# Cross-attention on one core: half of the x transposes moved from TensorE to block loads and VectorE

## The chip, the core and the metric

The kernel runs on one NeuronCore of a Trainium2 chip. The core has TensorE for matrix products (PE in the rows, its weight loads PEld), VectorE (DVE), ScalarE (ACT), GpSimd (POOL), and SyncE (SP), which here only issues transfers. Transfers run on 16 DMA engines; SP and ACT each have a queue of their own in front of them (q1 is SP's, q10 is ACT's). The metric is the time on the device in microseconds, lower is better.

## What is computed

There are 32 batches. Each has an `x` and a `ctx` (called y in the kernel) of 128 channels by 1024 positions, fp32. Two layers of channel attention follow each other; cut to what matters:

```
# layer 0, per batch, 8 heads of 16 channels
attn = softmax(q^T k * scale)            # over channels of a head, 16 x 16
x1   = x + proj_p2r(v_y attn) + y + proj_r2p(v_x attn')
# layer 1: q, k from y, v from x1
scores = q k^T / sqrt(128);  out = softmax(scores) v
o   = Wo out + bo + x1
res = (o - mean(o)) * rsqrt(var(o) + 1e-5) * gn_w + gn_b     # mean over the batch's whole 128 x 1024
```

All attention is between channels, so every score comes from the Gram matrices of x and y over the 1024 positions, and the whole of both layers folds into two 128x128 matrices per batch, P and Q, with `o = P x + Q y + shift`.

## The kernel before

The batches are worked on in pairs, two pairs to one turn `h` of a loop, `u` = 0 or 1 names the pair and `b` = 0 or 1 the batch in it; batch `4h + 2u + b` lives in slot `2u + b` of each buffer. One **step** `(h, u)` does three things at once: the *front* of pair `(h, u)` (transposes and Gram matrices), the *middle* of the pair before it (scores, softmax, P and Q), and the *back* of pair `(h-1, u)` (`o = P x + Q y` from split operands, statistics, normalisation, store). Fourteen steps, from `(1, 0)` to `(7, 1)`, are of this full kind. Each engine's order is written out by hand in its own `step` function, and semaphores tie them together. Steps `(0, 0)` and `(0, 1)` fill the pipeline, two shorter ones at `h = 8` drain it.

The Gram product wants both operands with positions on the partitions, `t[slot]` (128 x 8 chunks x 257: 128 columns of x, 128 of y, and one of ones). How they are made:

- **x** is loaded once to `raw[slot][:, 0, :]` by SP (`load_x`, L212). TensorE transposes it in eight 128x128 pieces (`x_transpose`, L316) into the two PSUM banks `tpx`, half a batch each, and ACT copies each half to `t` (`xt_out`, L563). In a full step batch b=0 is transposed at the step's start and batch b=1 at two later places between Gram chunks.
- **y** is loaded twice: to `raw[slot][:, 1, :]` (`load_y`, L215) and in four block transfers to `y_blocks[slot]` (`load_blocks`, L221), laid out so that 32x32 block transposes on VectorE (`y_transpose`, L783) give the same as a full transpose. The source of a block transfer is 32 channels by 4 column ranges by 256 elements, its destination 128 partitions by 256 elements.

`raw` is needed in any case: ACT rounds it to `xy_hi` (`split_high`, L631) and POOL makes the remainder `xy_lo` (L1013) for the back. `gram_chunks` (L359) multiplies t with itself, two passes for each chunk, eight chunks to a batch; `m_products` and `pq_products` (L455 to L469) make P and Q; `out_half` (L379 to L384) is the back on TensorE; `normalise` and `store` (L652, L658) the back on ACT. SP refills a slot of `raw` and `y_blocks` in `refill_slot` as soon as the step that read it lets go of it, so loads are asked for almost a full turn of the loop (two steps) ahead of their use.

The first batches (h = 0) are transposed by TensorE alone, x and y.

Of the kernel before, what the change touches and what calls it, by code (L numbers as in the profile page):

```python
# [25 lines left out]
def cross_attention_pair_kernel(nc, x, y, weights, vectors, quad_rows, consts, out):  # L26
# [13 lines left out]
    with ctx:  # L40
        def sb(name, shape, dt=f32):
            return ctx.enter_context(nc.sbuf_tensor(name, shape, dt))
# [4 lines left out]
        def sem(name):  # L47
            return ctx.enter_context(nc.semaphore(name))
# [23 lines left out]
        mask6 = sb("mask6", [C, 6, W32])  # L72
        raw = [sb(f"raw{n}", [C, 2, N]) for n in range(4)]
        y_blocks = [sb(f"y_blocks{n}", [C, QUADS, N // QUADS]) for n in range(4)]
        xy_hi = [sb(f"xy_hi{n}", [C, 2, N], f32r) for n in range(4)]
        xy_lo = [sb(f"xy_lo{n}", [C, 2, N], f32r) for n in range(4)]

# [50 lines left out]
        x_in = [sem(f"x_in{n}") for n in range(4)]  # L128
        y_in = [sem(f"y_in{n}") for n in range(4)]
        blocks_in = [sem(f"blocks_in{n}") for n in range(4)]  # L130
        x_half_in = [sem(f"x_half_in{n}") for n in range(2)]
        y_half_in = [sem(f"y_half_in{n}") for n in range(2)]
        stored = [sem(f"stored{n}") for n in range(4)]
# [1 line left out]
        attn_zero = sem("attn_zero")  # L135
        warm_set = sem("warm_set")
        ones_set = sem("ones_set")
        x_transposed = sem("x_transposed")
        y_early_done = sem("y_early_done")
        xt_ready = sem("xt_ready")  # L140
        yt_ready = sem("yt_ready")
        gram_done = sem("gram_done")
        gram_ready = sem("gram_ready")
# [66 lines left out]
        def _(sp):  # L210
# [31 lines left out]
            def refill_slot(h, u, b, first):  # L242
                n = 4 * h + 2 * u + b
                sp.wait_ge(split_hi, 2 * n + 2)
                sp.wait_ge(split_lo, 2 * n + 2)
                sp.wait_ge(x_transposed, 2 * n + 2)
                load_x(h + 1, 2 * u + b)
                if first:
                    sp.wait_ge(y_early_done, 2 * n + 2)
                    load_y(h + 1, 2 * u + b)  # L250
                    if u == 1:
                        load_blocks(h + 1, 2 * u + b)
                else:
# [37 lines left out]
        def _(pe):  # L291
# [12 lines left out]
            pe.wait_ge(consts_in, 16)  # L304
            pe.wait_ge(ones_set, TB)

            def x_transpose(h, u, b, i):

                slot = 2 * u + b
                n = 2 * (4 * h + slot) + i  # L310
                if i == 0:
                    pe.wait_ge(x_in[slot], 16 * (h + 1))
                pe.wait_ge(xt_ready, n - 1)
                chunks = raw[slot][:, 0, :].rearrange("c (r m) -> c m r", m=CH)
                for c in range(HC):
                    mm = pe.transpose(tpx[i][:, c, :], chunks[:, HC * i + c], ident)  # L316
                mm.then_inc(x_transposed, 1)

            def x_transpose_early(n, i):

                if n == 0:
                    pe.wait_ge(x_half_in[i], 16)
                elif i == 0:
                    pe.wait_ge(x_in[n], 16)
                if n > 0:
                    pe.wait_ge(xt_ready, 2 * n - 1 + i)
# [3 lines left out]
                mm.then_inc(x_transposed, 1)  # L330

            def y_transpose_early(n, i):

# [12 lines left out]
            def gram_chunks(h, u, b, begin, end):  # L346

                slot = 2 * u + b
                n = 4 * h + slot
                if begin == 0 and end == CH:  # L350
                    pe.wait_ge(xt_ready, 2 * n + 2)
                    pe.wait_ge(yt_ready, 2 * n + 2)
                elif begin % HC == 0:
                    pe.wait_ge(xt_ready, 2 * n + begin // HC + 1)
# [118 lines left out]
            def step(h, u, front, middle, back):  # L473
# [31 lines left out]
                    pq_products(p - 1)  # L505
                    gram_chunks(h, u, 1, 6, 8)
                elif front:
                    x_transpose(h, u, 0, 0)
                    x_transpose(h, u, 0, 1)
# [45 lines left out]
        def _(act):  # L555
            def xt_out(h, u, b, i):

                slot = 2 * u + b
                n = 4 * h + slot
                act.wait_ge(x_transposed, 2 * n + i + 1)  # L560
                if i == 0 and not (isinstance(n, int) and n < TB):
                    act.wait_ge(gram_done, n - TB + 1)
                act.activation(t[slot][:, HC * i:HC * (i + 1), 0:C], tpx[i][:, :, :], ACT.Copy)\  # L563
                    .then_inc(xt_ready, 1)

            def keys_times_sums(p):

# [24 lines left out]
            def exponent(p):  # L592
                act.wait_ge(shifted, p + 1)
                act.activation(probs[:, :, :], sc[:, :, :], ACT.Exp).then_inc(exp_ready, 1)
# [65 lines left out]
            def step(h, u, front, middle, back):  # L660
                p = 2 * h + u
                if front and not middle:
                    xt_out(h, u, 0, 0)
# [10 lines left out]
                elif front and not back:  # L674
# [2 lines left out]
                    u12_out(p - 1)  # L677
                    split_high(h, u, 0, 0, back)
                    exponent(p - 1)
                    gram_out(p, 0)  # L680
                    xt_out(h, u, 1, 0)
                    xt_out(h, u, 1, 1)
                    z_out(p - 1)
                    split_high(h, u, 0, 1, back)
                    split_high(h, u, 1, 0, back)
                    pq_high(p - 1, 1 - u)
                    gram_out(p, 1)
# [2 lines left out]
                elif front:  # L690
# [39 lines left out]
            steps(act, step)  # L730


        @block.vector
        def _(dve):
# [38 lines left out]
            def y_transpose(h, u, b, i):  # L773

                slot = 2 * u + b
                n = 4 * h + slot
                if i == 0:
                    dve.wait_ge(blocks_in[slot], 16 * QUADS * h)
                    if not (isinstance(n, int) and n < TB):
                        dve.wait_ge(gram_done, n - TB + 1)  # L780
                blocks = y_blocks[slot][:, :, :].rearrange("p i (c m) -> p m i c", c=W32)
                dst = t[slot][:, HC * i:HC * (i + 1), C:2 * C].rearrange("p m (i c) -> p m i c", c=W32)
                dve.transpose(dst, blocks[:, HC * i:HC * (i + 1)]).then_inc(yt_ready, 1)  # L783

            def pq_low(p, parity):
                dve.wait_ge(pqhi_ready, p + 1)
# [142 lines left out]
            def step(h, u, front, middle, back):  # L929
# [17 lines left out]
                    pq_low(p - 1, 1 - u)  # L947
                elif front:
                    y_transpose(h, u, 0, 0)
                    u3_out(p - 1)  # L950
                    y_transpose(h, u, 0, 1)
                    half_stats(h - 1, u, 0, 0)
# [123 lines left out]
```

## Time and profile before

| | |
|---|---|
| runs | 351.82 us median of 3 (349.54 to 351.96) |
| the profiled execution's own time | 351.63 us |
| its span, first to last instruction | 349.7 us |
| TensorE busy | 335.8 us (96%) |
| ScalarE busy | 251.5 us (72%) |
| VectorE busy | 230.7 us (66%) |
| GpSimd busy | 188.9 us (54%) |
| moved by DMA | 66.39 MB, mean 190 GB/s |
| one full step | 20.2 us |

The profiled execution took 351.63 us, 1.9 us more than its span, and stands 0.2 us under the median of the runs. "Busy" is the time in which an engine executes; for transfers, the share is a mean over the 16 DMA engines, so 0.25 means the equivalent of four of them. A step's length is read from the start of its first x transpose to that of the next step, 157.2 to 177.4 us in the rows used below.

### The profile page before, as it was taken

To read this page: it belongs to the slowest core of one execution; us is meant where nothing else is said; L and a number is where in the kernel's file an instruction comes from. 1 tells how busy PE (TensorE), PEld (TensorE's weight loads), DVE (VectorE), ACT (ScalarE), POOL (GpSimd) and SP (SyncE) were. 2 spreads that over 40 slices of the span, in tenths; PEclk is the share of its full clock that TensorE was granted. 3 is DMA by queue.
4 is the path that set the end of the run, shared out by engine and by line. 5 is a ranking of instruction groups with operands and counts; after the bars stand their busy time and mean duration, and the time that the engine had idled before them with its cause. 6 is when DMAs were issued, how large, how long until landed. Compare 5 with 4: busy or idle time off the path is not lost.

```text
span 349.7 us, 8291 instructions
## 1 busy us (share of the span) xinstructions
PE 335.8 (96%) x2678; PEld 281.5 (80%) x2678; DVE 230.7 (66%) x649; ACT 251.5 (72%) x410; POOL 188.9 (54%) x277
## 2 busy tenths in 40 slices
PE   6999999999999999999999999999999999999980
PEld 3788888797888889788888979888887988887760
DVE  2365694848668494866759485675948576692864
ACT  2546787778778787778878777887878787786332
POOL 0673892754819184572919467390937639092010
PEclk9899999999999999999999999999999999999995
DMA  7937566566575746556585656648575661203014
GB/s 232 382 119 243 178 201 186 205 214 236 179 275 180 274 148 219 201 189 255 180 275 177 247 174 192 254 146 272 180 221 185 199 242 49 120 0 122 0 43 200
DMA packets 29643, 66.39 MB, mean 190 GB/s; under 512 B 2368, under 2 KB 16960, under 8 KB 29632
## 3 DMA queue, kind: packets, MB, share of 16 engines
q1 hardware_dynamic: 25600, 51.57, 45.6%
q10 hardware_dynamic: 4032, 14.68, 10.7%
q8 instruction: 6, 0.10, 0.1%
q14 instruction: 5, 0.04, 0.0%
HBM read 49.47 MB, written 16.78 MB: 189 GB/s over the span
## 4 chain that ended last, share of the span: by engine, by line
PE 92%; DVE 3%; issue 2%; DMA 1%; ACT 1%; SPq 0%; POOLq 0%; POOL 0%
PE gacc L359 33%; PE oacc L379 9%; PE oacc L384 8%; PE oacc L380 8%; PE tpx L316 7%; PE mid L469 4%; PE mid L403 4%; PE mid L446 4%; PE mid L455 2%; PE mid L406 2%; PE mid L456 2%; DMA raw<-in_ctx 1%; PE mid L458 1%; PE mid L457 1%; PE mid L416 1%
## 5 line engine op out<-in xcount | busy, mean ns | idle before, releaser
L1013 POOL TENSOR_TENSOR xy_lo<-raw,xy_hi 128x256 fp32r<-128x256 f32 x256 | 177.8, 733 | 128.3 <-ACT xy_hi L631 128.3
L359 PE MATMUL gacc<-t 128*128 128x257 f32 x512 | 126.2, 389 | 0.8 <-ACT t L563 0.8
L359 PEld LDWEIGHTS gacc<-t 128*128 128x128 f32 x512 | 93.4, 192 | 14.8 <-issue 2.6
L631 ACT ACTIVATE xy_hi<-raw 128x1024 fp32r<-128x1024 f32 x64 | 67.1, 1051 | 0.0
L783 DVE STREAM_TRANSPOSE t<-y_blocks 128x512 f32<-128x512 f32 x56 | 64.5, 1152 | 0.0
L379 PE MATMUL oacc<-xy_hi,pq_hi 128*128 128x512 f32 x124 | 51.9, 419 | 0.4 <-ACT pq_hi L610 0.2
L380 PE MATMUL oacc<-xy_lo,pq_hi 128*128 128x512 f32 x124 | 48.9, 395 | 0.0
L563 ACT ACTIVATE t<-tpx 128x512 f32<-128x512 f32 x64 | 38.0, 597 | 9.3 <-PE tpx L329 8.4
L638 ACT ACTIVATE res<-oacc 128x512 f32<-128x512 f32 x60 | 35.7, 595 | 11.6 <-PE oacc L384 9.9
L794 DVE BATCH_NORM_STATS2 hstat<-res 128x6 f32<-128x512 f32 x60 | 39.4, 676 | 6.2 <-ACT res L638 6.2
L384 PE MATMUL oacc<-xy_hi,pq_lo 128*128 128x512 f32 x124 | 39.0, 395 | 0.0
L787 DVE TENSOR_TENSOR pq_lo<-mid,pq_hi 128x512 fp32r<-128x512 f32 x16 | 11.1, 691 | 41.5 <-ACT pq_hi L610 41.5
L652 ACT ACTIVATE res<-res,nbias,nscale 128x1024 f32<-128x1024 f32 x29 | 35.9, 1236 | 0.5
L316 PEld LDWEIGHTS tpx<-cst,raw 128*128 128x128 f32 x224 | 31.4, 190 | 2.8
L316 PE MATMUL tpx<-cst,raw 128*128 128x128 f32 x224 | 31.6, 274 | 0.0
L619 ACT ACTIVATE gram<-gacc 128x257 f32<-128x257 f32 x32 | 12.3, 386 | 23.8 <-PE gacc L359 23.8
L379 PEld LDWEIGHTS oacc<-xy_hi,pq_hi 128*128 128x128 f32 x124 | 23.3, 188 | 7.1 <-issue 1.1
L384 PEld LDWEIGHTS oacc<-xy_hi,pq_lo 128*128 128x128 f32 x124 | 23.3, 188 | 5.6
L380 PEld LDWEIGHTS oacc<-xy_lo,pq_hi 128*128 128x128 f32 x124 | 23.4, 188 | 4.1
L1020 POOL TENSOR_TENSOR rstd<-var,cst 128x2 f32<-128x2 f32 (+1 forms) x17 | 11.5, 674 | 27.8 <-DVE var L834 26.3
L872 DVE SCALAR_TENSOR_TENSOR u<-wt,gram,mid 128x128 f32<-128x128 f32 x32 | 9.7, 345 | 24.0 <-PE mid L406 24.0
L903 DVE TENSOR_TENSOR attn<-mid,sinv 32x192 f32<-32x192 f32 x64 | 22.5, 351 | 0.7
(116 smaller groups left out, 427.3 us busy)
## 6 DMA issues: line engine op xcount, KB each, us to landing
raw<-in_x SPq DMA_DIRECT2D x31, 512.0 KB, 7.8
raw<-in_ctx SPq DMA_DIRECT2D x31, 512.0 KB, 9.4
y_blocks<-in_ctx SPq DMA_DIRECT2D x112, 128.0 KB
out<-res ACTq DMA_DIRECT2D x28, 512.0 KB, 6.4
out<-res SPq DMA_DIRECT2D x4, 512.0 KB, 2.6
wt<-in_weights SPq DMA_DIRECT2D x1, 896.0 KB, 6.8
raw<-in_x SPq DMA_DIRECT2D x2, 256.0 KB, 4.1
raw<-in_ctx SPq DMA_DIRECT2D x2, 256.0 KB, 5.2
```

Of the source, the lines that this page charges most:

```text
L316: mm = pe.transpose(tpx[i][:, c, :], chunks[:, HC * i + c], ident)
L359: mm = pe.matmul(gacc[:, 0:2 * C + 1], t[slot][:, c, C:2 * C], t[slot][:, c, :], start=(c == 0), stop=(c == CH - 1))
L379: pe.matmul(bank[:, :], whi, xy_hi[slot][:, s, cols], start=(s == 0), stop=False)
L380: pe.matmul(bank[:, :], whi, xy_lo[slot][:, s, cols], start=False, stop=False)
L384: mm = pe.matmul(bank[:, :], pq_lo[u][:, b, s, :], xy_hi[slot][:, s, cols], start=False, stop=(s == 1))
L563: act.activation(t[slot][:, HC * i:HC * (i + 1), 0:C], tpx[i][:, :, :], ACT.Copy)\
L631: act.activation(xy_hi[slot][:, s, :], raw[slot][:, s, :], ACT.Copy).then_inc(split_hi, 1)
L638: act.activation(res[2 * u + b][:, half * HALF:(half + 1) * HALF], oacc[half][:, :], ACT.Copy)\
L652: act.activation(res[2 * u + b][:, :], res[2 * u + b][:, :], ACT.Identity, bias=nbias[:, b:b + 1], scale=nscale[:, b:b + 1]).then_inc(norm ...
L783: dve.transpose(dst, blocks[:, HC * i:HC * (i + 1)]).then_inc(yt_ready, 1)
L794: dve.bn_stats(hstat[:, b, half, :], res[2 * u + b][:, half * HALF:(half + 1) * HALF])\
L1013: piece = pool.tensor_tensor(xy_lo[slot][:, s, cols], raw[slot][:, s, cols], xy_hi[slot][:, s, cols].bitcast(f32), ALU.subtract)
```

## The change

For each pair's second batch (b=1) of the turns h = 1 to 7, x takes y's way into `t`: ACT's queue loads it in four block transfers into one of two new buffers `x_blocks` (`load_x_quarter`, spread over ACT's step, one step ahead of use), and VectorE transposes it in two instructions (its new `x_transpose`). TensorE's `x_transpose` and ACT's `xt_out` are left with b=0 there. `raw` still gets x of every batch. The semaphores `x_transposed` and `xt_ready` are split by b. On VectorE the two `y_transpose` of b=1 move to later places.

```diff
+        x_blocks = [sb(f"x_blocks{n}", [C, QUADS, N // QUADS]) for n in range(2)]
...
-                sp.wait_ge(x_transposed, 2 * n + 2)
+                if first or b == 0:
+                    sp.wait_ge(x_transposed[b], 2 * (2 * h + u) + 2)
...
                     out_half(h - 1, u, 1, 1)
-                    x_transpose(h, u, 1, 0)
                     gram_chunks(h, u, 0, 0, 3)
                     z_operands(p - 1)
                     gram_chunks(h, u, 0, 3, 4)
                     z_products(p - 1)
                     gram_chunks(h, u, 0, 4, 8)
-                    x_transpose(h, u, 1, 1)
                     group_moments(p - 2)
...
+            def load_x_quarter(h, u, i, refill):
+
+                if refill:
+                    batch, slot = (4 * h + 3, 1) if u == 0 else (4 * h + 5, 0)
+                    if i == 0 and not (isinstance(h, int) and h == 0):
+                        act.wait_ge(xt_ready[1], 2 * (2 * h + u))
+                    blocks = x[batch].rearrange("(i c) (a m) -> i a c m", c=W32, a=QUADS)
+                    act.dma_start(x_blocks[slot][:, i, :], blocks[i]).then_inc(x_blocks_in[slot], 16)
...
                     exponent(p - 1)
+                    load_x_quarter(h, u, 0, refill)
                     out_to_sbuf(h - 1, u, 1, 0)
                     split_high(h, u, 0, 1, back)
                     out_to_sbuf(h - 1, u, 1, 1)
-                    xt_out(h, u, 1, 0)
+                    load_x_quarter(h, u, 1, refill)
                     split_high(h, u, 1, 0, back)
                     z_out(p - 1)
+                    load_x_quarter(h, u, 2, refill)
                     gram_out(p, 0)
-                    xt_out(h, u, 1, 1)
                     split_high(h, u, 1, 1, back)
+                    load_x_quarter(h, u, 3, refill)
...
+            def x_transpose(h, u, i):
+
+                n = 4 * h + 2 * u + 1
+                if i == 0:
+                    dve.wait_ge(x_blocks_in[u], 16 * QUADS * h)
+                    dve.wait_ge(gram_done, n - TB + 1)
+                blocks = x_blocks[u][:, :, :].rearrange("p i (c m) -> p m i c", c=W32)
+                dst = t[2 * u + 1][:, HC * i:HC * (i + 1), 0:C].rearrange("p m (i c) -> p m i c", c=W32)
+                dve.transpose(dst, blocks[:, HC * i:HC * (i + 1)]).then_inc(xt_ready[1], 1)
...
                     y_transpose(h, u, 0, 0)
+                    x_transpose(h, u, 0)
                     u3_out(p - 1)
                     y_transpose(h, u, 0, 1)
+                    x_transpose(h, u, 1)
                     half_stats(h - 1, u, 0, 0)
                     shift_scores(p - 1)
                     half_stats(h - 1, u, 0, 1)
                     softmax_out(p - 1)
-                    y_transpose(h, u, 1, 0)
                     half_stats(h - 1, u, 1, 0)
                     half_stats(h - 1, u, 1, 1)
                     half_moments(p - 2)
                     partition_moments(p - 2, u)
-                    y_transpose(h, u, 1, 1)
+                    y_transpose(h, u, 1, 0)
                     variance(p - 2, u)
                     n12_out(p - 1)
                     n3_out(p - 1)
                     c_out(p - 1, 1 - u)
+                    y_transpose(h, u, 1, 1)
                     pq_low(p - 1, 1 - u)
```

The start of a full step on VectorE, from the transpose of the first half of y to the statistics of the back. Before:

```order
L783 STREAM_TRANSPOSE t<-y_blocks 128x4x128
L870 REGISTER_ALU
L872 SCALAR_TENSOR_TENSOR u<-wt,gram,mid 128x128 x2
L783 STREAM_TRANSPOSE t<-y_blocks 128x4x128
L793 ISA
L794 BN_STATS hstat<-res 128x6
```

The same place after the change:

```order
L807 STREAM_TRANSPOSE t<-y_blocks 128x4x128
L814 REGISTER_ALU
L817 STREAM_TRANSPOSE t<-x_blocks 128x4x128
L904 REGISTER_ALU
L906 SCALAR_TENSOR_TENSOR u<-wt,gram,mid 128x128 x2
L807 STREAM_TRANSPOSE t<-y_blocks 128x4x128
L817 STREAM_TRANSPOSE t<-x_blocks 128x4x128
L827 ISA
L828 BN_STATS hstat<-res 128x6
```

Two transposes from `x_blocks` stand there now, the first ahead of `u3_out` (writing `u`), the second ahead of the first statistics.

The middle of a full step on ScalarE, from the exponential (`mid<-mid`) to the third rounding of `raw`. Before:

```order
L594 ACTIVATE mid<-mid 128x192
L635 ISA
L638 ACTIVATE res<-oacc 128x512
L631 ACTIVATE xy_hi<-raw 128x1024
L635 REGISTER_ALU
L638 ACTIVATE res<-oacc 128x512
L560 ISA
L563 ACTIVATE t<-tpx 128x4x128
L630 REGISTER_ALU
L631 ACTIVATE xy_hi<-raw 128x1024
```

The same place after the change:

```order
L594 ACTIVATE mid<-mid 128x192
L667 ISA
L667 DMA x_blocks<-in_x 128x1x256
L635 ISA
L638 ACTIVATE res<-oacc 128x512
L631 ACTIVATE xy_hi<-raw 128x1024
L635 REGISTER_ALU
L638 ACTIVATE res<-oacc 128x512
L667 ISA
L667 DMA x_blocks<-in_x 128x1x256
L630 ISA
L631 ACTIVATE xy_hi<-raw 128x1024
```

Two of the step's four block transfers (`x_blocks<-in_x`) stand in this stretch, and one copy `t<-tpx` is gone. The other two stand behind the copy of z and behind the last `xy_hi`.

## Rows read from the trace of the kernel before

**Rows 1.** Busy time of each engine over two steps; columns are named.
```profile
core 0: us, PE busy (x) PEld busy (x) DVE busy (x) ACT busy (x) POOL busy (x), PEclk, DMA share, GB/s
157.00:197.00 40.00, 39.98 (x328) 33.91 (x327) 27.61 (x76) 31.85 (x52) 23.52 (x34) 1.00 0.63 211
```

**Rows 2.** The page's chain that ended last: share of the span by engine, by line.
```profile
PE 92%; DVE 3%; issue 2%; DMA 1%; ACT 1%; SPq 0%; POOLq 0%; POOL 0%
PE gacc L359 33%; PE oacc L379 9%; PE oacc L384 8%; PE oacc L380 8%; PE tpx L316 7%; PE mid L469 4%; PE mid L403 4%; PE mid L446 4%; PE mid L455 2%; PE mid L406 2%; PE mid L456 2%; DMA raw<-in_ctx 1%; PE mid L458 1%; PE mid L457 1%; PE mid L416 1%
```

**Rows 3.** Waits, 36 to 318 us: who for whom, us, times, longest.
```profile
POOL xy_lo L1013 <- ACT xy_hi L631: 109.6, 14, 8.3
DVE u L872 <- PE mid L406: 21.1, 14, 1.6
PEld gacc L359 <- issue: 2.4, 14, 0.2
```

**Rows 4.** DMA over one step, 157.2 to 177.4 us, in 40 slices, with queues.
```profile
DMA  9799999999522222222287993239993222222679
DMA packets 1988, 4.28 MB, mean 212 GB/s; under 512 B 130, under 2 KB 1213, under 8 KB 1988
q1 hardware_dynamic: 1737, 3.39, 50.7%
q10 hardware_dynamic: 251, 0.90, 12.8%
```

**Rows 5.** DMA, 194.6 to 196.2 us, only block transfers under way.
```profile
DMA packets 153, 0.15 MB, mean 95 GB/s; under 512 B 4, under 2 KB 153, under 8 KB 153
q1 hardware_dynamic: 153, 0.15, 27.3%
```

**Rows 6.** DMA, 163.0 to 165.0 us, only 4 KB rows under way.
```profile
DMA packets 55, 0.21 MB, mean 107 GB/s; under 512 B 3, under 2 KB 3, under 8 KB 55
q10 hardware_dynamic: 28, 0.11, 13.9%
q1 hardware_dynamic: 27, 0.10, 12.0%
```

**Rows 7.** DMA, 276 to 296 us, in 40 slices of 0.5 us.
```profile
DMA  8677999999999833322222679942222200000000
GB/s 127 131 145 309 356 281 301 375 336 379 410 401 434 344 139 127 131 96 92 98 98 96 152 276 406 262 98 96 92 104 98 92 25 25 8 0 0 0 0 0
```

**Rows 8.** Timeline of the last full step: start us, us, engine, line, operation.
```profile
308.11 1.11 DVE L783 STREAM_TRANSPOSE t<-y_blocks 128x512 f32<-128x512 f32 x1
311.29 1.15 DVE L783 STREAM_TRANSPOSE t<-y_blocks 128x512 f32<-128x512 f32 x1
314.12 1.99 PE L359 MATMUL gacc<-t 128*128 128x257 f32 x8
316.83 1.91 PE L359 MATMUL gacc<-t 128*128 128x257 f32 x8
```

**Rows 9.** DMA, 168.2 to 169.4 us, block transfers beside rows on all engines.
```profile
DMA packets 169, 0.38 MB, mean 317 GB/s; under 512 B 13, under 2 KB 97, under 8 KB 169
```

**Rows 10.** Instructions on the tile y_blocks: duration ns min/median/max.
```profile
L221 SPq DMA_DIRECT2D y_blocks<-in_ctx x112: 532/564/5219, 9.4 to 282.4; - x112
L783 DVE STREAM_TRANSPOSE t<-y_blocks x56: 1109/1142/1222, 36.7 to 311.3; 128x512 f32<-128x512 f32 x56
```

**Rows 11.** Timeline of weight loads around the second batch's transposes.
```profile
165.64 0.64 PEld L316 LDWEIGHTS tpx<-cst,raw 128*128 128x128 f32 x4
166.20 1.61 PEld L359 LDWEIGHTS gacc<-t 128*128 128x128 f32 x8
...
170.59 0.63 PEld L316 LDWEIGHTS tpx<-cst,raw 128*128 128x128 f32 x4
171.14 0.30 PEld L391 LDWEIGHTS stat<-mom,cst 128*128 128x128 f32 x2
171.36 0.30 PEld L455 LDWEIGHTS mid<-z,wt 128*128 128x128 f32 x2
```

**Rows 12.** Timeline of ScalarE in the same stretch.
```profile
169.92 0.81 ACT L605 ACTIVATE z<-mid 64x768 f32<-64x768 f32 x1
```

More of the change, by code:

```diff
@@ L130, in cross_attention_pair_kernel @@
         blocks_in = [sem(f"blocks_in{n}") for n in range(4)]
+        x_blocks_in = [sem(f"x_blocks_in{n}") for n in range(2)]
         x_half_in = [sem(f"x_half_in{n}") for n in range(2)]
@@ L137, in cross_attention_pair_kernel @@
         ones_set = sem("ones_set")
-        x_transposed = sem("x_transposed")
+        x_transposed = [sem(f"x_transposed{n}") for n in range(2)]
         y_early_done = sem("y_early_done")
-        xt_ready = sem("xt_ready")
+        xt_ready = [sem(f"xt_ready{n}") for n in range(2)]
         yt_ready = sem("yt_ready")
@@ L305, in _ @@
             pe.wait_ge(ones_set, TB)
-            def x_transpose(h, u, b, i):
-                slot = 2 * u + b
-                n = 2 * (4 * h + slot) + i
+            def x_transpose(h, u, i):
+                p = 2 * h + u
                 if i == 0:
-                    pe.wait_ge(x_in[slot], 16 * (h + 1))
-                pe.wait_ge(xt_ready, n - 1)
-                chunks = raw[slot][:, 0, :].rearrange("c (r m) -> c m r", m=CH)
+                    pe.wait_ge(x_in[2 * u], 16 * (h + 1))
+                pe.wait_ge(xt_ready[0], 2 * p - 1 + i)
+                chunks = raw[2 * u][:, 0, :].rearrange("c (r m) -> c m r", m=CH)
                 for c in range(HC):
                     mm = pe.transpose(tpx[i][:, c, :], chunks[:, HC * i + c], ident)
-                mm.then_inc(x_transposed, 1)
+                mm.then_inc(x_transposed[0], 1)
             def x_transpose_early(n, i):
@@ L325, in x_transpose_early @@
                 if n > 0:
-                    pe.wait_ge(xt_ready, 2 * n - 1 + i)
+                    pe.wait_ge(xt_ready[(n - 1) % 2], 2 * ((n - 1) // 2) + 1 + i)
                 for c in range(HC):
@@ L329, in x_transpose_early @@
                     mm = pe.transpose(tpx[i][:, c, :], raw[n][:, 0, cols], ident)
-                mm.then_inc(x_transposed, 1)
+                mm.then_inc(x_transposed[n % 2], 1)
             def y_transpose_early(n, i):
@@ L350, in gram_chunks @@
                 if begin == 0 and end == CH:
-                    pe.wait_ge(xt_ready, 2 * n + 2)
+                    pe.wait_ge(xt_ready[b], 2 * (2 * h + u) + 2)
                     pe.wait_ge(yt_ready, 2 * n + 2)
                 elif begin % HC == 0:
-                    pe.wait_ge(xt_ready, 2 * n + begin // HC + 1)
+                    pe.wait_ge(xt_ready[b], 2 * (2 * h + u) + begin // HC + 1)
                     pe.wait_ge(yt_ready, 2 * n + begin // HC + 1)
@@ L507, in step @@
                 elif front:
-                    x_transpose(h, u, 0, 0)
-                    x_transpose(h, u, 0, 1)
+                    x_transpose(h, u, 0)
+                    x_transpose(h, u, 1)
                     u_products(p - 1)
@@ L559, in xt_out @@
                 n = 4 * h + slot
-                act.wait_ge(x_transposed, 2 * n + i + 1)
+                act.wait_ge(x_transposed[b], 2 * (2 * h + u) + i + 1)
                 if i == 0 and not (isinstance(n, int) and n < TB):
@@ L563, in xt_out @@
                 act.activation(t[slot][:, HC * i:HC * (i + 1), 0:C], tpx[i][:, :, :], ACT.Copy)\
-                    .then_inc(xt_ready, 1)
+                    .then_inc(xt_ready[b], 1)
             def keys_times_sums(p):
@@ L658, in store, with step @@
                 act.dma_start(out[q], res[2 * u + b][:, :]).then_inc(stored[2 * u + b], 16)
-            def step(h, u, front, middle, back):
+            def load_x_quarter(h, u, i, refill):
[5 more added lines that the diff above has]
+                    act.dma_start(x_blocks[slot][:, i, :], blocks[i]).then_inc(x_blocks_in[slot], 16)
+            def step(h, u, front, middle, back, refill=True):
                 p = 2 * h + u
@@ L679, in step @@
                     exponent(p - 1)
+                    load_x_quarter(h, u, 0, True)
                     gram_out(p, 0)
                     xt_out(h, u, 1, 0)
+                    load_x_quarter(h, u, 1, True)
                     xt_out(h, u, 1, 1)
                     z_out(p - 1)
+                    load_x_quarter(h, u, 2, True)
                     split_high(h, u, 0, 1, back)
+                    load_x_quarter(h, u, 3, True)
                     split_high(h, u, 1, 0, back)
@@ L728, in step @@
                     normalise_last(h - 1, u, 1, range(1))
-            steps(act, step)
+            last = PAIRS // 2 - 1
+            step(0, 0, True, False, False)
+            step(0, 1, True, True, False)
+            with act.Fori(1, last) as i:
+                step(i, 0, True, True, True)
+                step(i, 1, True, True, True)
+            step(last, 0, True, True, True)
+            step(last, 1, True, True, True, refill=False)
+            step(last + 1, 0, False, True, True)
+            step(last + 1, 1, False, False, True)
         @block.vector
@@ L783, in y_transpose, with x_transpose @@
                 dve.transpose(dst, blocks[:, HC * i:HC * (i + 1)]).then_inc(yt_ready, 1)
+            def x_transpose(h, u, i):
+                n = 4 * h + 2 * u + 1
[5 more added lines that the diff above has]
+                dve.transpose(dst, blocks[:, HC * i:HC * (i + 1)]).then_inc(xt_ready[1], 1)
             def pq_low(p, parity):
@@ L949, in step @@
                     y_transpose(h, u, 0, 0)
+                    x_transpose(h, u, 0)
                     u3_out(p - 1)
                     y_transpose(h, u, 0, 1)
+                    x_transpose(h, u, 1)
                     half_stats(h - 1, u, 0, 0)
```

## The prediction

> **What bounds the kernel now.** I read the busy time of each engine first. Over two steps TensorE is busy 39.98 of 40 us at a granted clock of 1.00, that is at the upper of its two levels, 2.4 GHz; VectorE has 27.6 us, ScalarE 31.9 us [rows 1]. The chain of what ended last agrees: 92% of it is TensorE, and 7% of the span is the x transposes, L316 [rows 2]. The list of waits has the check: in the full steps the others wait for each other or for TensorE, and what TensorE's side shows are fractions of a microsecond put down to issue, none of them to a DMA [rows 3]. So the kernel is bound by TensorE, and by these views anything taken off TensorE is a gain.
>
> The mean DMA share of 0.62 [rows 1] looks harmless. It is a mean over 16 engines, so I looked at it in slices. Within one step the share is either near full or in the digit 2, and never below [rows 4]. In a stretch with nothing but 1 KB packets, which are the block transfers of `y_blocks`, the share is 27.3%, and 27.3% of 16 is 4.4 engines [rows 5]. A limit in the issuing could give that picture too. But in a stretch with no blocks at all, only 4 KB rows of `raw` loads and of stores, the share is 13.9% + 12.0% = 25.9%, again about four engines [rows 6]: twelve engines have done their part of these rows, four are late with theirs, and they are late because the blocks lie on them. So a block transfer is spread over 4 engines, not 16, and always the same four. Those four are the hidden resource: in the step of rows 4 they never rest. They rest only after 292.5 us, when the last loads of the kernel are in [rows 7]. No one waits for them, since SP asks for data almost two steps ahead.
>
> The Trainium skill, "DMA: Bandwidth & Descriptors", section "Why a DMA increments its semaphore by 16 and not by 1", says that a transfer from SP or ACT runs on the largest k up to 16 that divides the slowest dimension of both sides, and on the lowest-numbered k engines. By that rule blocks with a slowest dimension of 4 go to four engines, and the new ones from ACT's queue to the same four. The trace agrees for SP's queue; no block transfer stands in ACT's queue before the change, so for that queue the trace shows nothing. By the rule the sum below comes out; without it, with the new blocks on engines of their own, the first rival does, 344 us.
>
> **What the four engines carry.** Blocks: 153 - 4 = 149 packets of 1 KB in 1.6 us [rows 5] is 93 per us, so one block transfer of 128 packets takes the four 1.38 us. A transfer of 4 KB rows gives each engine 8; 52 such rows in 2 us on four engines [rows 6] is 6.5 per engine and us, so 1.23 us. One step has 1213 - 130 = 1083 packets of 1 KB [rows 4], 11.6 us, and four `raw` loads and two stores, 7.4 us. Together 19.0 us of a step of 20.2 us. That is nearly full, and the about 1 us that remains is used to work off the backlog of the start, so the share stays at four engines.
>
> **The change, part by part.** Durations are those of the one profiled execution.
>
> *Removed from TensorE.* Two groups of four transposes each step. From the first weight load of a group to that of what follows is 0.56 us (165.64 to 166.20) and 0.55 us (170.59 to 171.14) [rows 11]: 1.11 us a step, 15.5 us over 14 steps. That is the gain if nothing else binds.
>
> *Moved to VectorE.* Two transposes of the shape of `y_transpose`, 1.14 us each [rows 10], 2.3 us a step on an engine that has 13.8 of 20 us busy [rows 1]: room enough in the sum. The first lies in the idle time that VectorE has ahead of `u3_out`, 21.1 us in 14 waits, 1.5 us each [rows 3]. The second lies ahead of the scores. Cost on the path: about nothing to 0.2 us. But queued behind them on VectorE are `u3_out`, for which TensorE's scores wait, and then the whole softmax; a transpose that waits for its blocks stops them all.
>
> *ScalarE.* It loses two copies and issues four block transfers. The trace has no such issue on ACT. SP's took 0.56 us in the middle, 5.2 us at worst, when its queue was full [rows 10]. ACT's queue holds at most two stores and four blocks, so I take 0.56 us; a part of it lies under the ACTIVATE that runs meanwhile. From below it is nothing. This eats into the gain where z is copied: z ends at 170.73 [rows 12], TensorE comes for it at 171.36 [rows 11], and 1.1 us earlier in the changed kernel, so up to 0.5 us of wait a step, 6 us in all.
>
> *Added to the four engines.* Fourteen batches of four blocks, 56 transfers of 1.38 us: 77 us. The work of the four rises from 19.0 to 24.5 us a step, above the 20.2 us (or 19.1 us) that TensorE needs. So the lead of the loads is used up within the first steps, and from there on a step takes as long as its transfers. The gain of TensorE and the 0.5 us at z then lie in the waits for data and count nothing.
>
> **The sum.** The last blocks of y landed at about 292.4 us [rows 7]. With no rest before, the four engines get to that point 77 us later, and two more stores (those of one step) fall ahead of it by then, 2.5 us: 372 us. In the trace these blocks were transposed at 308.1 us, 16 us after they were there; now VectorE transposes at once, 1.1 us, and TensorE's Gram chunks begin at 373.1 us where they began at 314.1 us [rows 8], 59 us later. The second transpose of y now stands behind the chain of n12, n3 and c on VectorE, I take 0.4 us for that. The rest of the kernel, 314.1 to 349.7 us, needs no loads but one `raw` row set, which is not late. Span 349.7 + 59.4 = 409 us, and with the 1.9 us around it 411 us. The profiled execution (351.63 us) and the median of the runs (351.82 us) are the same within 0.2 us, so this stands against both.
>
> Bounds of the unknown price: the same 128 KB moved at the pace of 4 KB rows would take 1.23 us, 69 us in all, 403 us; if the blocks lay only in stretches where all 16 engines work, 84 packets in 1.2 us [rows 9] is 1.8 us each, but that holds at most for the 17 of 40 slices with a digit of 7 or more [rows 4] and gives 0.43 x 1.8 + 0.57 x 1.38 = 1.57 us, 88 us in all, 422 us.
>
> **Rivals.**
>
> *The new blocks run on other engines than SP's* (faster, 10%). Nothing of before shows ACT's queue with blocks. If they take four other engines, those have about 7.4 us of rows and 5.5 us of blocks a step, far from full, and TensorE's 1.11 us a step come through: 351.6 - 15.5 = 336 us, with the 6 us at z and some 2 us on VectorE 344 us. It decides at one point: whether the four engines carry more than a step's length. Below 1 us of added work a step this rival would hold even on the same four.
>
> *ACT's issues block as SP's do* (slower still, 6%). If the rings on the four engines are full, an issue could take the 4 to 5 us that SP's longest take [rows 10], and ACT is in the path with z and the Gram copies. Some 2.5 us a step on top, 35 us: 447 us. Against it: six transfers at most in ACT's queue, of which stores use all engines.
>
> *The lead of the loads hides it* (no change, 4%). Data lay ready for 16 us at the end; an excess of up to about 1 us a step would vanish in that. The excess here is 4.3 us over 14 steps, 60 us, so it needs a block price of a quarter of mine. Then the gain on TensorE and the losses at z and on VectorE would about cancel, 350 us.
>
> **Chances and range.** Forecast 80%, other engines 10%, blocked issues 6%, hidden 4%. A measurement of this kernel tells about 1% from no change. Faster by over 1%: 0.10. Within 1%: 0.04. Slower by over 1%: 0.86. The range takes in both bounds, 403 and 422 us, and goes somewhat further: down to 396 us, as the lead may be larger for some loads than the one I read, up to 430 us, as TensorE now pauses some 5 us a step and may be granted 1.2 GHz after a pause, and ACT's issues may stall a little.
>
> **What the changed profile would show.** If I am right: a DMA share that never falls under 0.25 up to about 372 us and stays in the digit 2 much longer in each step; steps of about 25 us; TensorE busy about 80%, waiting for `t` behind VectorE's transposes, and those for DMA landings. TensorE's own work falls by about 15 us and VectorE's rises by 32 us, both without effect. If the other engines are used: digits of 4 or 5 where there were 2s, steps of 19 to 20 us. If issues block: block issues on ACT of microseconds. Wrong altogether would be steps near 20 us with the share still at four engines, for then the four had room that I don't see.

## The result, and the profile after

The changed kernel takes 422.59 us (median of 4 runs, 419.67 to 424.07), the kernel before 350.68 us in the same comparison. The ratio is 1.2045, 95% interval 1.1998 to 1.2092: a fifth slower. Forecast were 411 us and a range of 396 to 430 us. The profiled execution took 421.45 us with a span of 419.6 us. The runs of one kernel mostly agree within 1.5%; where they do not, as in e1 below, the fastest run is the one that is compared.

The page of the changed kernel: busy time by engine, the granted clock of TensorE and the DMA share in 40 slices, the queues, and the chain that ended last.

```profile
PE 345.8 (82%) x2566; PEld 285.4 (68%) x2566; DVE 257.0 (61%) x677; ACT 235.6 (56%) x382; POOL 188.6 (45%) x277
...
PEclk9999689998989899698998989799896997989997
DMA  8775537545654557545565557445474455630204
...
q1 hardware_dynamic: 25600, 51.57, 38.0%
q10 hardware_dynamic: 11424, 22.02, 14.3%
...
DMA 37%; PE 34%; SPq 15%; DVE 7%; issue 5%; ACT 1%; DVEq 0%; POOLq 0%; POOL 0%; ACTq 0%
DMA x_blocks<-in_x 28%; PE gacc L361 12%; SPq L223 12%; DMA y_blocks<-in_ctx 8%; PE oacc L381 5%; PE oacc L382 4%; PE oacc L386 4%; PE mid L448 3%; SPq L217 2%; DVE u L906 1%; DMA raw<-in_ctx 1%; PE mid L418 1%; DVE t L817 1%; DVE t L807 1%; DVE attn L937 1%
```

TensorE was 92% of the chain [rows 2] and is 34% now; transfers are 37%, and SP's issues, of which one of blocks now takes up to 8.6 us, 15%. The mean share of the DMA engines went *down*, although 7.3 MB more are moved: the two queues have 38.0% + 14.3% of the 16 engines' span, where the page of the kernel before has 45.6% + 10.7%.

```profile
q1 hardware_dynamic: 25600, 51.57, 45.6%
q10 hardware_dynamic: 4032, 14.68, 10.7%
```

A reader of the mean alone would see transfers with more room than before. One step and a bit of it, 285 to 311 us in 40 slices of 0.65 us, shows what the mean hides:

```profile
DMA  9942993222222222258999922222222222299999
GB/s 301 380 189 99 378 399 115 101 109 102 99 102 104 95 90 98 96 132 202 364 359 320 315 73 84 96 90 98 95 88 95 95 95 95 95 227 359 334 310 295
```

It is the picture of [rows 4] with the stretches of the digit 2 (about four of 16 engines, near 95 GB/s) grown from two fifths of the slices (16 of 40) to over half (23 of 40). The waits between 36 and 390 us, for whom, sum in us, times, longest:

```profile
ACT mid L594 <- DVE mid L918: 85.8, 14, 12.3
...
PE mid L418 <- DVE u L906: 58.4, 13, 10.4
DVE t L817 <- DMA x_blocks<-in_x: 49.6, 9, 12.1
DVE t L807 <- DMA y_blocks<-in_ctx: 40.0, 7, 7.6
```

These are new against [rows 3]. VectorE stands 90 us in front of its transposes, waiting for x blocks (L817) or y blocks (L807); behind it stands `u3_out`, for which TensorE waits at the scores (L418), and the softmax, for which ScalarE waits (L594). The columns of the next view are the busy time of each engine in a stretch, granted clock, DMA share and GB/s:

```profile
280.00:320.00 40.00, 30.86 (x215) 25.87 (x213) 20.68 (x47) 23.67 (x40) 17.93 (x26) 0.94 0.56 188
320.00:360.00 40.00, 34.20 (x264) 28.48 (x265) 27.54 (x78) 21.92 (x36) 18.69 (x29) 0.85 0.51 170
```

TensorE is busy 31 to 34 of 40 us where it had 40 [rows 1]. From the starts of the x transposes, the first full step takes 32.8 us, with the longest wait for x blocks in it (12.05 us, up to 49.1 us), the second 20.4 us, and the others 23.6 to 26.7 us, 25.1 us in the mean.

The end of the loads, 365 to 385 us in slices of 0.5 us, to be read beside [rows 7]:

```profile
DMA  2289822222222222222989911100000000000000
GB/s 90 107 324 399 356 100 115 92 104 107 96 100 96 98 104 98 86 94 96 225 231 354 328 47 41 55 25 23 27 25 25 8 0 0 0 0 0 0 0 0
```

The four engines are all at work until about 376 us and one of them until 380.5 us (25 GB/s is a quarter of the four engines' pace); before it was 292 and 293 us. What ends last are 4 KB rows of `raw`; the last packet of a block ended at 379.4 us, before at 291.9 us. And the last full step on VectorE and TensorE, where [rows 8] has that of before:

```profile
370.38 1.10 DVE L807 STREAM_TRANSPOSE t<-y_blocks 128x512 f32<-128x512 f32 x1 [7.05 <-DMA y_blocks<-in_ctx]
...
381.51 1.12 DVE L807 STREAM_TRANSPOSE t<-y_blocks 128x512 f32<-128x512 f32 x1
...
384.25 1.99 PE L361 MATMUL gacc<-t 128*128 128x257 f32 x8
```

The first y transpose of that step, of batch b=0, waited 7.05 us for its blocks. Those of b=1 at 381.51 us did not wait any more.

### The profile page after: what moved, and what is told of

The parts are those of the page before. It is cut to its first block, busy times and chain, and to the rows that moved or that the text cites. A ratio compares the mean times of both kernels' runs of the same rounds, so it can differ in the third digit from the quotient of the medians.

```text
span 419.6 us, 8120 instructions
## 1 busy us (share of the span) xinstructions
PE 345.8 (82%) x2566; PEld 285.4 (68%) x2566; DVE 257.0 (61%) x677; ACT 235.6 (56%) x382; POOL 188.6 (45%) x277
## 3 DMA queue, kind: packets, MB, share of 16 engines
q10 hardware_dynamic: 11424, 22.02, 14.3%
## 4 chain that ended last, share of the span: by engine, by line
DMA 37%; PE 34%; SPq 15%; DVE 7%; issue 5%; ACT 1%; DVEq 0%; POOLq 0%; POOL 0%; ACTq 0%
DMA x_blocks<-in_x 28%; PE gacc L361 12%; SPq L223 12%; DMA y_blocks<-in_ctx 8%; PE oacc L381 5%; PE oacc L382 4%; PE oacc L386 4%; PE mid L448 3%; SPq L217 2%; DVE u L906 1%; DMA raw<-in_ctx 1%; PE mid L418 1%; DVE t L817 1%; DVE t L807 1%; DVE attn L937 1%
## 5 line engine op out<-in xcount | busy, mean ns | idle before, releaser
L807 DVE STREAM_TRANSPOSE t<-y_blocks 128x512 f32<-128x512 f32 x56 | 62.6, 1118 | 40.0 <-DMA y_blocks<-in_ctx 40.0
L381 PE MATMUL oacc<-xy_hi,pq_hi 128*128 128x512 f32 x124 | 61.6, 497 | 0.2 <-ACT pq_hi L610 0.2
L817 DVE STREAM_TRANSPOSE t<-x_blocks 128x512 f32<-128x512 f32 x28 | 30.6, 1093 | 49.6 <-DMA x_blocks<-in_x 49.6
L382 PE MATMUL oacc<-xy_lo,pq_hi 128*128 128x512 f32 x124 | 57.4, 463 | 0.0
L594 ACT ACTIVATE mid<-mid 128x192 f32<-128x192 f32 x16 | 5.0, 315 | 90.1 <-DVE mid L918 90.1
L418 PE MATMUL mid<-u,wt 128*32 128x64 f32 x128 | 6.0, 266 | 58.4 <-DVE u L906 58.4
L418 PEld LDWEIGHTS mid<-u,wt 128*32 128x32 f32 x128 | 3.2, 121 | 64.7 <-issue 64.7
L386 PE MATMUL oacc<-xy_hi,pq_lo 128*128 128x512 f32 x124 | 44.3, 442 | 0.0
L381 PEld LDWEIGHTS oacc<-xy_hi,pq_hi 128*128 128x128 f32 x124 | 28.8, 232 | 8.8 <-issue 1.7
L386 PEld LDWEIGHTS oacc<-xy_hi,pq_lo 128*128 128x128 f32 x124 | 27.9, 225 | 7.3
L382 PEld LDWEIGHTS oacc<-xy_lo,pq_hi 128*128 128x128 f32 x124 | 28.9, 233 | 5.5
L563 ACT ACTIVATE t<-tpx 128x512 f32<-128x512 f32 x36 | 21.2, 595 | 6.3 <-PE tpx L331 6.3
## 6 DMA issues: line engine op xcount, KB each, us to landing
raw<-in_x SPq DMA_DIRECT2D x31, 512.0 KB, 10.7
```

Of the source, the lines that this page charges most:

```text
L381: pe.matmul(bank[:, :], whi, xy_hi[slot][:, s, cols], start=(s == 0), stop=False)
L382: pe.matmul(bank[:, :], whi, xy_lo[slot][:, s, cols], start=False, stop=False)
L386: mm = pe.matmul(bank[:, :], pq_lo[u][:, b, s, :], xy_hi[slot][:, s, cols], start=False, stop=(s == 1))
```

## The experiments

Three theories are told apart. A: the block transfers of both queues lie on the same four engines, and the sum of these engines' work sets the time. B: the moves of compute, the longer order on VectorE and ACT's issues, lose it. C: the x blocks come late one by one, since they are asked for only a step ahead, whatever the sum is.

**e4: the disputed transfers alone.** The kernel before, TensorE transposing all of x, with the new loads at the same places and no reader. Cut from the edit: the function itself, in which ACT waits for the load before into the same buffer ahead of a new one, the same four calls in step (0, 1), and SP's wait for all of them at the end:

```diff
                     exponent(p - 1)
+                    load_x_quarter(h, u, 0, refill)
                     out_to_sbuf(h - 1, u, 1, 0)
...
                     xt_out(h, u, 1, 0)
+                    load_x_quarter(h, u, 1, refill)
...
                     z_out(p - 1)
+                    load_x_quarter(h, u, 2, refill)
...
                     split_high(h, u, 1, 1, back)
+                    load_x_quarter(h, u, 3, refill)
```

> The kernel before, with the 56 block loads of x on ACT's queue added at the places of the changed kernel, into buffers that nothing reads; TensorE still transposes all of x, so the output is the full one. It costs the disputed transfers alone. Theory: 77 to 88 us of work for the four engines, so the last load lands 80 to 90 us later than in before and the time is 405 to 425 us although no instruction waits for the new loads. Rival (the loss comes from VectorE waiting for the x blocks, or from its longer order): 351 us, or a few us more for ACT's issues.

Measured 423.80 us, ratio 1.2099 (1.2030 to 1.2167), as much as the changed kernel. No instruction reads what these loads bring, and the trace shows no wait for them, ACT's own and the one at the end included; they take the time from the loads of y, whose waits appear instead:

```profile
DVE t L817 <- DMA y_blocks<-in_ctx: 88.1, 24, 6.2
```

(L817 is here the line of `y_transpose`.) 88.1 us for y alone; in the changed kernel 49.6 for x and 40.0 for y, the same sum. So B is out, and so is C as the main cause: with no wait for x at all the time is the same. Where the changed kernel's chain names `x_blocks` with 28%, it names the load that happened to be last, not the cause by itself. On both traces no half microsecond between 40 and 374 us has fewer than four packets under way.

**e1: the x loads over 16 engines.** The same bytes in the same number of transfers and packets, cut so that a transfer fills one quadrant of 32 partitions:

```diff
-                    blocks = x[batch].rearrange("(i c) (a m) -> i a c m", c=W32, a=QUADS)
-                    act.dma_start(x_blocks[slot][:, i, :], blocks[i]).then_inc(x_blocks_in[slot], 16)
+                    blocks = x[batch].rearrange("(i c) (a m) -> a c i m", c=W32, a=QUADS)
+                    act.dma_start(x_blocks[slot][W32 * i:W32 * (i + 1), :, :], blocks[i]).then_inc(x_blocks_in[slot], 16)
```

> The changed kernel with the same 56 loads of x_blocks cut the other way: each transfer fills one quadrant of 32 partitions with 4 x 256 elements each, so the slowest dimension is 32 on both sides instead of 4. Bytes, packets (128 of 1 KB each), queue and places in ACT's order are the same. Theory (four engines carry the blocks of both queues, and those are the limit): spread over 16 engines, the x blocks add 77 to 88 us / 4 = about 20 us to each engine over the kernel and nothing to the four's excess; steps fall from 24.7 us to TensorE's 19 to 19.5 us, time 340 to 350 us. Rival (it is the new wait chain on VectorE, or ACT's issues, or ACT's queue as such, whatever the engines): stays within 5% of 422 us.

Measured 381.04 us in the fastest of four runs, the others 388.92 to 394.28, the median 389.01. The expectation is missed by any of them: roughly half of the loss is gone, not all. VectorE's waits in front of its transposes are for y now, 56.3 us, and only 2.5 us for x. The profiled execution took 389.10 us, and its trace shows that the four engines are still full, now to about 344 us (325 to 350 us, slices of 0.625 us):

```profile
DMA  2632462222999568999963222225994200000000
GB/s 103 208 89 92 113 169 92 92 84 85 306 349 249 174 206 306 365 421 408 390 256 151 108 107 93 92 97 147 357 329 123 82 23 25 23 28 26 7 0 0
```

344 less 292 is 52 us of more work for the four, where I had expected about 20 us. The records of the packets account for it in two parts. A 1 KB packet of a spread load took 62.6 ns in the mean, so its 8 packets on each engine make 56 x 8 x 62.6 ns = 28 us. And SP's own block packets beside them took 57.0 ns where they took 50.7 ns in before: 112 x 32 x 6.3 ns = 23 us. Together 51 us, all of it on engines that had no room.

**e5: e1's transfers alone, without its compute.** e4 with e1's cut.

> The kernel before with 56 idle loads of x as in e4 (nothing reads them, TensorE transposes all of x), but cut by quadrants, so spread over 16 engines; y_blocks stay on four. In e1 the same transfers left 389 us where I had expected 340 to 350. Theory (the spread loads themselves load the four too and slow the block packets beside them: in e1's trace the four are busy to 344 us instead of 292, with 1 KB packets of SP's queue at 57 ns instead of 51): again 380 to 395 us. Rival (in e1 it is the changed orders of VectorE and TensorE that lose the time): 351 us.

Measured 383.56 us, ratio 1.0934 (1.0870 to 1.0998). That is within 1% of e1's fastest run: the transfers alone give the loss, and the changed orders of VectorE and TensorE are not needed for it. The packets have the same two parts, in the trace of a run of 382.77 us: 60.4 ns for one of a spread load, 56 x 8 x 60.4 ns = 27 us, and 55.9 ns for SP's blocks, 112 x 32 x 5.2 ns = 19 us; 46 us in sum, and the last packet of a block ended at 338.0 us instead of 291.9. Why packets take longer beside spread loads was not tried.

**e6 and e7: one or two of the four quarters.** Cut from the edit: GpSimd fills the quarters that are not loaded with zeros at the start, and VectorE waits for that once.

```diff
-                    act.dma_start(x_blocks[slot][:, i, :], blocks[i]).then_inc(x_blocks_in[slot], 16)
+                    if i < 1:                       # 2 in e7
+                        act.dma_start(x_blocks[slot][:, i, :], blocks[i]).then_inc(x_blocks_in[slot], 16)
...
-                    dve.wait_ge(x_blocks_in[u], 16 * QUADS * h)
+                    dve.wait_ge(x_blocks_in[u], 16 * 1 * h)
```

> The changed kernel with one of the four block transfers of each batch left (14 instead of 56); the other three quarters of x_blocks hold zeros, so x of the second batches is transposed from wrong data, in the same time. Theory (the work of the four engines sets the end, 1.54 us a transfer by the last landing of the changed kernel's trace against before): the last step's y blocks land at 281.5 + 14 x 1.54 + 1 = 304 us, and from there to the end it is 49 us as in the changed kernel's trace: 353 us of span, 355 us. Rival (a step is long because its x blocks are late, not because of the engines' sum): with a quarter of the blocks they are in time, 337 to 340 us as in e2.

> As e6 with two of four transfers left (28). Theory: 21.6 us more than e6, 376 us. Rival (late x blocks alone): below 350 us.

Measured 358.36 us with 14 transfers and 383.21 us with 28; with 56 it is 422.59 us. So the time grows with the number of transfers, (422.59 - 358.36) / 42 = 1.53 us for each, 1.77 us between 14 and 28 and 1.41 us between 28 and 56. Both lie a little above the theory's 355 and 376 us, and far above the rival's. VectorE's waits in front of its transposes are for y blocks, 23.0 us in e6 and 43.6 us in e7; for x blocks there are none in e6 and 4.8 us in e7. This is what A says, and it gives A a price.

**e2 and e11: both x and y over 16 engines.** e1, and in SP's `load_blocks`:

```diff
-                blocks = y[4 * h + n].rearrange("(i c) (a m) -> i a c m", c=W32, a=QUADS)
+                blocks = y[4 * h + n].rearrange("(i c) (a m) -> a c i m", c=W32, a=QUADS)
                 for i in range(QUADS):
-                    sp.dma_start(y_blocks[n][:, i, :], blocks[i]).then_inc(blocks_in[n], 16)
+                    sp.dma_start(y_blocks[n][W32 * i:W32 * (i + 1), :, :], blocks[i]).then_inc(blocks_in[n], 16)
```

> As e1, and SP's loads of y_blocks cut the same way. Theory: TensorE is the limit in e1 already, so this is e1 within 1.5%, at most a few us less where a load came late; the DMA share no longer rests at 0.25 but falls to near 0 in parts of each step. Rival (in e1 the four engines still bind): clearly faster than e1, by over 2%.

> The kernel of e2 once more beside e10 and before on one chip: 336 to 339 us, ratio 0.96 to before.

Measured 337.27 us, ratio 0.9641 (0.9601 to 0.9681), and in a later comparison 338.12 us, 0.9653 (0.9628 to 0.9677). It beats both kernels, and it has all the compute of the changed one. By e2's expectation it should have been like e1; the rival written down there holds, since in e1 the four engines still bound. In e2 TensorE is the limit again, busy 37.98 of 38 us. Its page, busy time; busy time over two steps, with the columns of [rows 1]; and the DMA share over one step:

```profile
PE 321.3 (96%) x2566; PEld 267.7 (80%) x2566; DVE 261.4 (78%) x677; ACT 234.5 (70%) x382; POOL 188.4 (56%) x277
```

```profile
150.00:188.00 38.00, 37.98 (x309) 31.87 (x309) 31.64 (x80) 29.16 (x48) 23.42 (x34) 1.00 0.80 250
```

```profile
DMA  9999999999999999998244000152999894399999
q1 hardware_dynamic: 1729, 3.15, 56.1%
q10 hardware_dynamic: 864, 1.57, 26.3%
```

The mean share is 0.80, higher than in either kernel (0.63 in [rows 1], 0.51 and 0.56 above), and yet VectorE never waits for a block: there are zeros in the slices, that is time in which all 16 have next to nothing left to do. The step is 19.3 us.

**e3: the spread of y in the kernel before.**

> The kernel before with only SP's y_blocks loads cut by quadrants. Theory: TensorE binds there and the four busy engines are hidden by the lead of the loads, so the time is that of before within 0.5%, while the DMA share shows slices near 0 and SP's issues of blocks no longer take up to 5 us. Rival (the four engines already cost before something): faster by over 1%.

Measured 349.49 us, ratio 0.9991 (0.9969 to 1.0013). No effect, as expected: four full engines cost nothing as long as their loads have a lead. SP's issues of blocks take 1.2 us at most, not 5.2. In the trace the share over the step of [rows 4] falls to zero for a quarter of the time:

```profile
DMA  9989999989995000000000099989999993098999
```

**e9: e5 with y spread too**, so the kernel before with all 73.7 MB and every block load over 16 engines.

> The kernel before with the 56 idle loads of x as in e5 and with y_blocks spread too. Theory (the cost was the fill of four engines, not the bytes: 73.7 MB at the spread of 16 fit into 340 us): the time of before within 1%, 348 to 354 us. Rival (the added 7.3 MB cost something by themselves, also when they are spread): over 356 us.

Measured 350.00 us, ratio 1.0005 (0.9982 to 1.0027). The same idle bytes that cost 73 us on four engines (e4) cost nothing on sixteen. With y still on four engines they cost 32 us (e5), so the loads of both queues have to be spread. It was the distribution and not the amount.

**e10: the compute alone.** e11 without any load of x_blocks.

> The changed kernel with y_blocks spread and without any load of x_blocks (the second batches' x is zeros in the Gram products; VectorE and TensorE do all their instructions). It prices the moves of compute alone. Theory: TensorE's 15.5 us come off 350.5 us, less up to 6 us at z without ACT's issues mattering: 335 to 338 us, the same as e11 within 0.5%. Rival (e2 still loses time to its transfers): over 1% faster than e11.

Measured 337.96 us, 0.9639 (0.9606 to 0.9672), where e11 has 338.12 us. So in e11 the x loads are free, and the moves of compute are worth about 12 us.

**e8: only y spread, x on four.**

> The changed kernel with only SP's y_blocks spread by quadrants, x_blocks on four engines as they were. Theory: the four then have per step four x transfers of 1.5 us, 6 us, a quarter of the y blocks and their rows, 7.4 us, together some 17 to 18 us of 19: TensorE binds again, 337 to 345 us. Rival (ACT's queue and its issues are at fault): stays above 380 us.

Measured 358.82 us, ratio 1.0232 (1.0149 to 1.0314) to the kernel before: neither. It fits C at work, by itself. One wait of VectorE is left for a DMA, and only for x:

```profile
DVE t L817 <- DMA x_blocks<-in_x: 27.6, 12, 5.5
```

2.3 us in each of 12 steps; the time is 21 us over e2's. By an estimate from the packets' mean times, a step has 4 x 32 x 54 ns = 6.9 us of x blocks on each of the four, 8 x 8 x 74 ns = 4.7 us of y and 7.4 us of rows. That is 19.0 us, under e2's step of 19.3 us, and a step takes 21 us here (from the end of one wait for x at 205.86 us to the next at 227.09 us it is 21.2 us). So the four are nearly full, as in the kernel before, but their sum does not set the step: in 5% of the half microseconds between 40 and 300 us fewer than 3.5 packets are under way in the mean, which never happens in the changed kernel. What differs from the kernel before is the lead, almost two steps there, and here the step before. The last x block for the wait that ends at 227.09 us was issued at 217.61 us, and SP's loads of `raw` and y, issued from 217.06 us on, came beside it. In slices over about a step, 200 to 220 us, the four have little but x blocks under way from 213.5 to 217.5 us, and the digit is 9 at the wait that ends at 205.86 us:

```profile
DMA  9899999999999999999999996642222221126997
```

The expectation, 337 to 345 us, was wrong in taking "less than a step's work" for enough. That it is the short lead is argued: no run changed the lead alone.

## Why the prediction was right

*What bounds the kernel.* Right. TensorE bound the kernel before and the four engines were full behind it at no cost: e3 takes their load away and gains nothing. (The prediction quotes a mean share of 0.62 where [rows 1] has 0.63; nothing hangs on it.) Reading the share of 0.25 as four engines, not as a slow issuer, is shown by e2 and e3: cut the other way the same bytes in packets of the same 1 KB fill the slices to 9 and leave others at 0. That ACT's queue would use the *same* four had no row before; e4 shows it, since loads that nobody reads, on ACT's queue, move the last block packet of SP's queue from 291.9 to 378.7 us, while the share stays at four engines. The rule of the Trainium skill ("DMA: Bandwidth & Descriptors", section "Why a DMA increments its semaphore by 16 and not by 1": the largest k up to 16 that divides both slowest dimensions, on the lowest-numbered engines) gave this ahead of the runs, and the runs agree on the count: a slowest dimension of 4 filled four engines, one of 32 filled sixteen. Which four they are by number, no trace here shows.

*Removed from TensorE, 1.11 us a step.* Nearly. With the transfers out of the way (e2) a step is 19.3 us against 20.2, 0.9 us less, about 12 us in 14 steps, and 12 to 13 us of time. In e2 z is done at 162.58 us and TensorE loads its next weights at 162.78 us, 0.33 us after those of the small product ahead of it, where it took 0.22 us before [rows 11]:

```profile
161.77 0.81 ACT L605 ACTIVATE z<-mid 64x768 f32<-64x768 f32 x1
```

```profile
162.45 0.40 PEld L393 LDWEIGHTS stat<-mom,cst 128*128 128x128 f32 x2
162.78 0.30 PEld L457 LDWEIGHTS mid<-z,wt 128*128 128x128 f32 x2
```

So the wait at z is about 0.1 us a step and not up to 0.5 us. The rest of the missing 0.2 us is not followed up. The other-engines rival gave 344 us for this case and would have been 6 us too high.

*VectorE and ScalarE.* Right that they cost about nothing (e10). An issue of a block on ACT took 547 ns in the middle, as SP's, and once 4.7 us; the rival of blocked issues did not come true:

```profile
L667 ACTq DMA_DIRECT2D x_blocks<-in_x x56: 539/547/4678, 24.8 to 357.6; - x56
```

*Added to the four engines, 56 transfers of 1.38 us.* This term was too small: by the last block packets it is (379.4 - 291.9 - 2.5) / 56 = 1.52 us, with the 2.5 us for two stores that the prediction takes off, and 1.53 us by e6 against the changed kernel. The 1.38 us came from a stretch with nothing but blocks [rows 5], at 46 ns a packet. Over the whole kernel a 1 KB packet took 50.7 ns before and 51.1 ns on ACT's queue after; [rows 9] has a stretch of the slower kind, with rows on all engines. The prediction used that stretch for its upper bound alone, 1.57 us, which lies nearer to what was measured than its middle value. The difference makes 7.4 us: the last block was forecast for 372 us and came at 379.4 us.

*The way from the last landing to the end.* The second error, of 3 us. I let the kernel wait for the blocks of the last batch, b=1, with 1.5 us from there to the Gram chunks. The last wait of the trace is for the blocks of b=0 and ends at 370.4 us; from there the step runs through its own order and comes to the Gram chunks at 384.25 us, 4.9 us after the last block packet. The blocks of b=1 lay ready when VectorE came for them at 381.51 us. 7.4 + 3.3 = 10.7 us, which is 411 to 422 us. So the measured 422.59 us lies just above the upper of the two bounds on the price, 422 us, and inside the range by what was added on top of it.

*Rivals.* Hidden by the lead: not so even at 14 transfers, 358 us (e6), though six of e6's steps still take 19.3 us before they go to 21.4 and more, as if the lead were used up only then. That lateness could come from a short lead alone (C) was not among my rivals; e8 points to it, at 21 us, though e4 shows the whole loss of the changed kernel without a wait for x.

*What the profile would show.* A share never under 0.25 to the end of the loads, steps of about 25 us (25.1 us in the mean), TensorE at 82%, waits for landings in front of VectorE's transposes: as said. Not foreseen was the first step of 32.8 us. VectorE's work rose by 26.3 us instead of 32, and TensorE's did not fall by 15 us. The granted clock fell as I had feared as a possibility: in a stretch behind a pause of 5.00 us TensorE was granted 0.50, 1.2 GHz, and a pass of the back took 0.63 us, where the mean before is 0.395 us. Columns of the first row are as in [rows 1].

```profile
350.00:352.00 2.00, 2.00 (x6) 1.54 (x5) 1.96 (x8) 1.07 (x3) 0.00 (x0) 0.50 1.02 331
```

```profile
347.00 0.44 PE L418 MATMUL mid<-u,wt 128*32 128x64 f32 x8 [5.00 <-DVE u L906]
...
351.16 0.63 PE L382 MATMUL oacc<-xy_lo,pq_hi 128*128 128x512 f32 x1
```

That is why TensorE's busy time went *up*, 335.8 to 345.8 us, with 112 transposes less: the mean of the same pass went from 395 to 463 ns. What it costs in time was not tried; where the next landing sets the step it should be nothing, and it may be a part of the 13.9 us that the last step takes from its last wait to the Gram chunks.

## What to carry to other kernels

Translate the DMA share into engines and look at it in slices of half a microsecond: a floor at a fixed fraction of 16 that never goes lower is a few engines that never rest, and the mean over 16 says nothing of them. Before moving work from an engine to "free" transfers, count the work of the busiest DMA engines per step against the step, and price a transfer with the others at work; then give the transfers a slowest dimension of 32 on both sides, which here turned +20% into -3.5% with one rearranged pattern in each of the two loading functions. Spread all block loads or expect half the gain: spreading the new ones alone left 381 us (e1). And a nearly full engine seems to need loads with a lead: 19.0 us of work a step cost nothing with two steps of lead (e3), and about as much came with a loss of 21 us where the lead was one step (e8).

## What was not expected of the hardware

- A block transfer with a slowest dimension of 32 is issued in less time than one with 4, for the same 128 packets of 1 KB: on ACT 328 ns in the middle in e2 against 547 ns in the changed kernel.

```profile
L667 ACTq DMA_DIRECT2D x_blocks<-in_x x56: 317/328/555, 24.5 to 278.5; - x56
```

- Packets of 1 KB take longer when sixteen engines fill 32 partitions (66 ns in the mean in e2) than when four engines fill 128 (51 ns), and others beside them are slower too (e1, e5). The median is 46 ns in both kernels, so it is a part of the packets that takes longer. Whether that comes from the partitions written or from the number of engines was not told apart.
